# An attention kernel's first pair of heads: order of its constants, angles and products, and squares of the decay tables

### What is the reference?

```python
x = x + layernorm(attn(layernorm(x)))      # 16 heads, complex q, k, v of 64 numbers, D = 256, N = 512
x = x + layernorm(ffn(layernorm(x)))       # 768 hidden, weights of 8 bits, silu(gate) * up

def attn(x):
    q, k, v = cproj(x, Wq), cproj(x, Wk), cproj(x, Wv)             # complex
    qr, kr = q * exp(1j * t * om), k * exp(1j * t * om)            # rotation by angles t * om
    E = exp(clip(-mu * |i - j|, -30, 0))                           # decay table of a head
    s = real(qr @ conj(kr).T);  qn = sum |q|^2;  kn = sum |k|^2
    V = sigma^2 / (2 mu) * (1 - E^2) + eta^2 + gamma^2
    maha = max(qn + E^2 * kn - 2 E * s, 0) / V
    A = softmax(causal(coef * log1p(maha / nu) - DH / 2 * log V))
    return concat(real(A @ v), imag(A @ v)) @ Wo
```

### Which lines change?

The power (-1/2) of x's variance is taken on GpSimd ahead of the whole turns of the first angles, x is turned on TensorE ahead of the sum of these angles, and the first sines move behind the logarithms on ScalarE. VectorE's steps for the heads' constants (`NCO`, `v_t3`, the copy of `nco`) stand in one run ahead of the first rotations. The first two loads of decay tables bring one table of a head and not two: the squared table comes from `square_decay`, a Square on ScalarE with scale -0.5 of the table of -2E, for four heads, and GpSimd waits for `e2_act` and not for the load. The written-out orders of the first pair's and the second pair's work on the four engines change, with other numbers of `keep_busy`.

```diff
@@ -58,7 +58,7 @@
 ABS, SOFT, T0, T1, T2, T3, INV, COEF = 43, 16, 32, 33, 34, 35, 39, 50
 PAR = 7
 
-V_EXP, V_E, V_LN, V_TABLES, V_NCO = 8, 16, 19, 30, 34
+V_EXP, V_E, V_LN, V_TABLES, V_NCO = 8, 16, 19, 34, 32
 
 
 def build(nc, x_d, wqkv_d, wo_d, omega_d, par_d, wg_d, wu_d, wd_d, out_d):
@@ -203,6 +203,7 @@
         ang_rdy = [sem(f"ang_rdy{k}") for k in range(OWN + ROPES - 1)]
         ang_pe = [sem(f"ang_pe{k}") for k in range(OWN + ROPES - 1)]
         phase_act = [sem(f"phase_act{k}") for k in range(OWN + ROPES - 1)]
+        e2_act = sem("e2_act")
         sin_act = [sem(f"sin_act{k}") for k in range(OWN + ROPES - 1)]
         wqk_hi = sem("wqk_hi")
         wqk_lo = sem("wqk_lo")
@@ -408,8 +409,8 @@
             for k in range(2):
                 sp.dma_start(vec_rows(k), (v_e, v_e2)[k]).then_inc(vec_out[0], 16)
             sp.wait_ge(vec_out[0], 32)
-            first_tables(0, 0, 2)
-            first_tables(1, 0, 2)
+            first_tables(0, 0, 1)
+            first_tables(1, 0, 1)
             sp.wait_ge(wqk_lo, 2)
             sp.wait_ge(wv_lo, 1)
             load_weights(2)
@@ -476,9 +477,9 @@
             pool.wait_ge(om_in, 16)
             pool.tensor_scalar(om2[:, :], om[:, 0:OWN + ROPES - 1], 1.0 / (2 * math.pi), None, ALU.mult).then_inc(om_pool, 1)
             pool.wait_ge(om_pool, 1)
-            whole_turns(pool, 0)
             pool.wait_ge(x_ln, 3)
             pool.tensor_tensor(rstd[:, :], rstd[:, :], mhalf[:, :], ALU.pow).then_inc(x_root, 1)
+            whole_turns(pool, 0)
 
             pool.wait_ge(x_norm, NT)
             for m in range(2):
@@ -529,22 +530,21 @@
                 pool.wait_ge(wqk_lo, 3 + m)
 
             c1 = counts(1)
-            pool.wait_ge(x_tr, KT)
-            whole_turns(pool, 3)
+            whole_turns(pool, 4)
             pool.wait_ge(x_tr, KT)
             whole_turns(pool, 2)
+            whole_turns(pool, 3)
+            first_low_qk(0)
             whole_turns(pool, 1)
             low_v(0)
-            first_low_qk(0)
             first_low_qk(1)
             pool.wait_ge(sq_act, c0[4] + 4)
             pool.tensor_tensor(sq[:, 1, 0, :], sq[:, 1, 0, :], sq[:, 1, 1, :], ALU.add).then_inc(sum_pool, 1)
-            whole_turns(pool, 4)
-            pool.wait_ge(ang_rdy[4], 2)
+            pool.wait_ge(sum_pool, c0[2] + 2)
             first_real(0, 1)
             first_real(0, 0)
             first_real(1, 0)
-            pool.wait_ge(first_tab[0][0], 32)
+            pool.wait_ge(e2_act, 1)
             decay_norm(c0, 0, 0, 0)
             pool.wait_ge(ek_pool, c0[8] + 1)
             first_real(1, 1)
@@ -552,24 +552,24 @@
             decay_norm(c0, 0, 2, 0)
             low_v(1)
             decay_norm(c0, 0, 3, 0)
-            pool.wait_ge(ek_pool, c0[8] + 4)
-            rotated(c1, 1, 0, 1, 0)
+            pool.wait_ge(e2_act, 2)
             decay_norm(c0, 1, 0, 0)
             pool.wait_ge(ek_pool, c0[8] + 5)
             rotated(c1, 1, 0, 0, 0)
             decay_norm(c0, 1, 1, 0)
             pool.wait_ge(ek_pool, c0[8] + 6)
+            rotated(c1, 1, 0, 1, 0)
+            sum_squares(c1, 0)
+            decay_norm(c0, 1, 2, 0)
+            decay_norm(c0, 1, 3, 0)
+            pool.wait_ge(ek_pool, c0[8] + 8)
             rotated(c1, 1, 0, 1, 1)
             rotated(c1, 1, 0, 0, 1)
-            sum_squares(c1, 0)
-            decay_norm(c0, 1, 2, 0)
             sum_squares(c1, 1)
             pool.wait_ge(sum_pool, c1[2] + 2)
             rotated(c1, 1, 1, 0, 0)
-            decay_norm(c0, 1, 3, 0)
-            pool.wait_ge(ek_pool, c0[8] + 8)
             rotated(c1, 1, 1, 0, 1)
-            pool.wait_ge(first_tab[1][0], 32)
+            pool.wait_ge(e2_act, 3)
             decay_norm(c1, 0, 0, 1)
             decay_norm(c1, 0, 1, 1)
             pool.wait_ge(ek_pool, c1[8] + 2)
@@ -786,52 +786,54 @@
                     mm(bank[:, :], ident[:, :], tokens, start=True, stop=True)
 
             c1 = counts(1)
-            keep_busy(2, py)
-            sum_angles(pe, 0)
+            keep_busy(3, py)
             for j in range(NT):
                 x_turn(j)
-            pe.wait_ge(ang_rdy[0], 3)
-            keep_busy(2, py)
+            sum_angles(pe, 0)
             first_project(0, 0)
             first_project(0, 1)
             first_project(1, 0)
             first_project(1, 1)
+            pe.wait_ge(ang_rdy[0], 3)
+            keep_busy(2, py)
+            spread_constants()
+            sum_angles(pe, 2)
+            first_norm_q()
+            first_norms_k()
             sum_angles(pe, 1)
-            sum_angles(pe, 2)
-            first_norms_k()
-            spread_constants()
-            first_norm_q()
             sum_angles(pe, 4)
+            pe.wait_ge(qb_dve, c0[1] + 1)
+            keep_busy(2, py)
             scores(c0, 0, 0, 0)
             scores(c0, 0, 0, 1)
-            pe.wait_ge(kn_act, c0[2] + 2)
-            project(c1, 1, 0, 0)
-            project(c1, 1, 0, 1)
-            scores(c0, 0, 0, 2)
-            sum_angles(pe, 3)
-            scores(c0, 0, 0, 3)
-            project(c1, 1, 1, 0)
-            project(c1, 1, 1, 1)
             pe.wait_ge(ang_rdy[2], 3)
             pe.wait_ge(ang_rdy[4], 3)
             values(c0, 0, 0)
+            pe.wait_ge(kn_act, c0[2] + 2)
+            project(c1, 1, 0, 0)
+            scores(c0, 0, 0, 2)
+            project(c1, 1, 0, 1)
+            scores(c0, 0, 0, 3)
             scores(c0, 0, 1, 0)
+            sum_angles(pe, 3)
             scores(c0, 0, 1, 1)
-            pe.wait_ge(qb_dve, c0[1] + 1)
-            keep_busy(3, py)
+            keep_busy(1, py)
+            project(c1, 1, 1, 0)
             scores(c0, 0, 1, 2)
             pe.wait_ge(ang_rdy[1], 3)
             pe.wait_ge(ang_rdy[3], 3)
             values(c0, 0, 1)
+            keep_busy(1, py)
+            project(c1, 1, 1, 1)
+            scores(c0, 0, 1, 3)
+            keep_busy(8, py)
+            norms_k(c1)
             turn(c0, 0, 0)
-            norms_k(c1)
-            scores(c0, 0, 1, 3)
-            keep_busy(2, py)
+            turn(c0, 0, 1)
             norm_q(c1)
-            turn(c0, 0, 1)
             scores(c1, 1, 0, 0)
             scores(c1, 1, 0, 1)
-            keep_busy(1, py)
+            keep_busy(2, py)
             scores(c1, 1, 0, 2)
 
             def last_turn(c, hh, n):
@@ -1051,6 +1053,10 @@
                 rope_sine(k)
                 rope_cosine(k)
 
+            def square_decay(g, hh):
+                act.wait_ge(first_tab[g][0], 32)
+                act.activation(tabs[g][:, 3 * hh + E2_T, :], tabs[g][:, 3 * hh + E_T, :], ACT.Square, scale=-0.5).then_inc(e2_act, 1)
+
             def x_high(kt):
                 act.wait_ge(x_tr, kt + 1)
                 act.activation(xt[:, kt, 0, :], pp[kt][:, :], ACT.Copy).then_inc(x_hi, 1)
@@ -1058,10 +1064,8 @@
             act.wait_ge(p_dve, V_EXP)
             a_step(act.activation(v_e, v_e, ACT.Exp))
             first_high(1)
-            rope_sine(0)
             x_high(0)
             x_high(1)
-            rope_cosine(0)
 
             def first_square(z, r):
                 act.wait_ge(proj, counts(0)[4] + 2 * z + r + 1)
@@ -1112,52 +1116,57 @@
 
             c0 = counts(0)
             c1 = counts(1)
+            phases(act, 2)
             act.wait_ge(p_dve, V_LN)
             a_step(act.activation(v_t3, v_vn, ACT.Ln))
             a_step(act.activation(v_lnv, v_v, ACT.Ln))
+            first_high(2)
+            high_qk(1)
             first_square(0, 0)
-            first_high(2)
-            phases(act, 1)
-            high_qk(1)
+            rope_sines(0)
             first_square(0, 1)
             first_square(1, 0)
             first_square(1, 1)
-            phases(act, 2)
+            high_v(1)
             phases(act, 4)
+            square_decay(0, 0)
+            phases(act, 1)
             rope_sines(2)
-            rope_sines(1)
             act.wait_ge(nco_dve, 1)
             keep_norm_k(c0, 0, 0)
-            high_qk(2)
+            square_decay(0, 1)
+            square_decay(1, 0)
+            rope_sines(1)
             keep_norm_k(c0, 0, 1)
             rope_sines(4)
             phases(act, 3)
+            log(c0, 0, 0, 0)
             square(c1, 0, 0)
-            high_v(1)
             square(c1, 0, 1)
-            log(c0, 0, 0, 0)
             log(c0, 0, 1, 0)
             log(c0, 0, 2, 0)
+            high_qk(2)
             log(c0, 0, 3, 0)
+            log(c0, 1, 0, 0)
+            rope_sines(3)
             square(c1, 1, 0)
-            rope_sines(3)
             exp(c0, 0, 0)
-            keep_values(c0, 0, 0)
             square(c1, 1, 1)
             exp(c0, 0, 1)
             exp(c0, 0, 2)
-            log(c0, 1, 0, 0)
+            exp(c0, 0, 3)
+            keep_values(c0, 0, 0)
+            exp(c0, 1, 0)
             log(c0, 1, 1, 0)
-            keep_turned(c0, 0, 0)
             keep_values(c0, 0, 1)
             log(c0, 1, 2, 0)
             keep_norm_k(c1, 1, 0)
```

(118 more changed lines are left out.)

### What did one profiled run look like?

One profiled execution on the slowest core, in us unless ns is written; L12 is line 12 of the kernel. 1 busy time (PEld: TensorE's weight loads), 2 busy tenths in 40 slices (PEclk: granted clock), 3 DMA queues, 4 the chain that ended last, 5 costly groups with the idle time before them and its releaser, 6 DMA issues.

```text
span 300.2 us, 4902 instructions; the slowest of 8 cores (279.5 to 300.2 us)
## 1 busy us (share of the span) xinstructions
PE 280.6 (93%) x1446; PEld 218.0 (73%) x1446; DVE 235.1 (78%) x549; ACT 212.3 (71%) x444; POOL 201.6 (67%) x200
## 2 busy tenths in 40 slices
PE   2997999999999999999999999999999999998990
PEld 1462667556897789688968896888789779866980
DVE  3699496985896988798879887989999897386445
ACT  4793696986868766866686678668968979716641
POOL 4779359675896867687769876887899770012461
PEclk9999688888888888888888888889999999999996
DMA  6349969419851575059006990650080010000002
GB/s 155 126 59 126 219 48 75 125 69 275 234 180 49 109 241 183 30 112 302 10 1 144 254 338 1 144 173 0 9 236 4 0 36 3 0 2 1 0 2 71
DMA packets 13499, 31.13 MB, mean 104 GB/s; under 512 B 1072, under 2 KB 2336, under 8 KB 13472
## 3 DMA queue, kind: packets, MB, share of 16 engines
q1 hardware_dynamic: 12816, 28.44, 39.0%
q0 software_dynamic: 464, 2.36, 2.4%
q10 hardware_dynamic: 192, 0.01, 0.0%
HBM read 27.01 MB, written 3.79 MB: 103 GB/s over the span
## 4 chain that ended last, share of the span: by engine, by line
PE 66%; DMA 12%; DVE 7%; SPq 4%; ACT 4%; issue 3%; POOL 2%; POOLq 0%; DVEq 0%; ACTq 0%
PE pa L683 11%; PE py L749 11%; PE ps L726 10%; PE po L761 9%; PE pp L714 6%; DMA rope_d<-xn 5%; PE pp L738 5%; DMA vec_d<-vec 5%; PE pa L694 2%; SPq L389 2%; PE pa L702 2%; DMA w_raw<-wqkv 1%; PE pa L899 1%; PE ps L899 1%; PE py L786 1%
## 5 line engine op out<-in xcount | busy, mean ns | idle before, releaser
L502 POOL TENSOR_TENSOR qk<-rm 64x512 f32<-64x512 f32 x56 | 77.7, 1387 | 11.5 <-DVE rm L1314 8.1
L511 POOL TENSOR_TENSOR ek<-tabs,kn 128x512 f32<-128x512 f32 (+1 forms) x64 | 56.4, 887 | 30.8 <-DVE lg L1409 15.0
L1415 DVE CUSTOM_DVE_ANT_0 lg<-lg,tabs,nco 128x512 f32<-128x512 f32 (+1 forms) x64 | 54.2, 867 | 1.7 <-DMA tabs<-vec_d 1.5
L683 PE MATMUL pa<-xt,wt 128*128 128x512 f32 x168 | 53.8, 462 | 0.0
L726 PE MATMUL ps<-qk 128*128 128x512 f32 (+3 forms) x128 | 51.9, 495 | 0.7 <-DVE lg L1409 0.6
L749 PEld LDWEIGHTS py<-pt,vt 128*128 128x128 f32 x280 | 42.3, 212 | 5.6 <-ACT pt L1106 1.9
L749 PE MATMUL py<-pt,vt 128*128 128x128 f32 x280 | 45.0, 297 | 1.0 <-ACT pt L1106 1.0
L683 PEld LDWEIGHTS pa<-xt,wt 128*128 128x128 f32 x168 | 34.9, 213 | 10.3 <-issue 4.2
L1400 DVE TENSOR_TENSOR ps<-ps,tabs 128x512 f32<-128x512 f32 (+1 forms) x64 | 31.5, 494 | 10.7 <-PE ps L726 9.9
L1106 ACT ACTIVATE pt<-pp 128x512 f32<-128x512 f32 (+3 forms) x57 | 24.9, 437 | 18.8 <-PE pp L738 18.4
L1314 DVE TENSOR_TENSOR rm<-pa,tabs 128x512 f32<-128x512 f32 x56 | 36.5, 679 | 0.9 <-ACT sq L1076 0.7
(11 more groups left out here) (227 smaller groups left out, 453.9 us busy)
## 6 DMA issues: line engine op xcount, KB each, us to landing
tabs<-vec_d SPq DMA_DIRECT2D x6, 1536.0 KB, 12.3
w_raw<-wqkv SPq DMA_DIRECT2D x7, 768.0 KB, 12.9
tabs<-rope_d SPq DMA_DIRECT2D x6, 512.0 KB, 7.3
tabs<-vec_d SPq DMA_DIRECT2D x4, 512.0 KB, 12.6
wot<-wo SPq DMA_DIRECT2D x8, 256.0 KB, 5.9
rope_d<-rope_w SPq DMA_DIRECT2D x7, 256.0 KB
tabs<-vec_d SPq DMA_DIRECT2D x4, 256.0 KB, 12.1
w_raw<-wqkv SPq DMA_DIRECT2D x3, 256.0 KB, 5.8
```

What stands on the lines that cost most here:

```text
L502: pool.tensor_tensor(qk[part * DH:(part + 1) * DH, g % 2, z * HH + hh, :], rm[row, 2 * part, :], rm[row, 2 * part + 1, :], ALU.add if part ...
L511: pool.tensor_tensor(ek[:, n % 2, 0:w], tab(par, hh, E2_T, w), kn[:, hh, 0:w], ALU.mult).then_inc(ek_pool, 1)
L683: last = mm(pa[r][:, :], wproj(g, z, kt, a, r * P, (r + 1) * P), xt[:, kt, b, :], start=(n == 0), stop=(n == 3 * KT - 1))
L1415: dve.tensor_tensor_reduce(lg[:, hh, at(n)], lg[:, hh, at(n)], tab(g % 2, hh, T3_T, w), head_nco(g, hh, 0), 3e38, ALU.add, ALU.min, nmax[: ...
```

### How long did it take before?

| | |
|---|---|
| time, median of 3 (lowest, highest) | 300.68 us (300.37, 301.45) |
| the profiled execution's own time, its span on the slowest core (core 6) | 302.08 us, 300.2 us |
| spans of the eight cores | 297.4, 299.0, 279.5, 283.7, 279.7, 282.6, 300.2, 297.7 us |
| their mean granted TensorE clock | 0.881, 0.887, 0.985, 0.983, 0.982, 0.984, 0.879, 0.879 |
| busy on core 6 | TensorE 280.6, VectorE 235.1, ScalarE 212.3, GpSimd 201.6 us |
| core 6, 24 to 32 us: TensorE busy, granted clock | 6.32 of 8 us, 0.98 |
| core 6, 32 to 40 us: TensorE busy, VectorE busy, granted clock | 8.00 of 8 us, 3.63 of 8 us, 0.59 |
| core 6, 40 to 48 us and 48 to 56 us: granted clock | 0.86, 0.81 |
| core 6, 0 to 75 us: busy | TensorE 66.14, VectorE 55.27, ScalarE 55.04, GpSimd 51.69 us |
| core 6, 100 to 125 us: TensorE busy, granted clock | 25.00 of 25 us, 0.81 |

### What was expected?

Bound: the first pair's chain from angles and constants to first score until 40 us, then VectorE; TensorE in later pairs. Gross 8.5 us less 3 us for waits left 5.5 us: 295.2 us, between 291.3 and 299.8 us.

### Faster or slower?

Faster: a run takes 6.3% less time than it did.

The kernel after took 281.63 us (281.05 to 282.04), against 300.52 us (300.25 to 301.45) for the kernel before beside it: ratio 0.9365, interval 0.9338 to 0.9391, 18.9 us less. Repeated unchanged beside those, the kernel after took 282.83 us against 287.25 us: ratio 0.985, interval 0.979 to 0.990, or 4.4 us less.

The account below looks back on a forecast made before the run.

Parts of the forecast that it names:

- 5.5 us off 300.68 us: Whole kernel: 8.5 us gross gain less 3 us for waits that come up behind, giving 295.2 us.
- a first pair that ends earlier moves the end by about as much: Slowest core: TensorE is busy all through the later pairs, so time won in the first pair shortens the whole.
- The projections about 3 us earlier: First pair, TensorE: projections, starting at 16.54 us behind the angles, start about 3 us earlier as x no longer needs those.
- The rotations still near 19.5 us: First pair, VectorE: rotations do not follow the projections, since their sines now come after the logarithms; start near 19.5 us.
- The first score 7 us earlier: First pair: constants done while ScalarE makes sines; VectorE's 4.24 us idle and four steps, about 3 us, leave the path.
- The wait of 1.52 us for the third table would end: Decay loads: tables 1 MB shorter should also end the 1.52 us wait for the last table.
- 3 us taken off for waits behind: Deduction from 8.5 us gross, as GpSimd and ScalarE have nearly as much to do between 40 and 70 us.
- The squares holding up GpSimd: Rival: squared tables delay GpSimd's first product by more than the 7 us won, giving 302 us; slower overall 0.09.
- the forecast 0.58: ScalarE: four added squares of 0.58 us each, 2.3 us, counted against the gain.
- One table load fell away: ScalarE: one table load of 1.28 us falls away, set against the time of the four squares.

### Why was the prediction wrong?

The forecast was 5.5 us off 300.68 us, thus 295.2 us; the time was 281.63 us. The main cause of the 18.9 us is the granted clock of TensorE in the later pairs. In the kernel before, four of eight cores ran at 0.81 from 42 to 43 us until about 202 us, and did 263 products in 50 us where cores at 1.00 did 297; these four took 297.4 to 300.2 us, the others 279.5 to 283.7 us. In the kernel after all eight ran the later pairs at 1.00 and took 278.3 to 279.9 us. About 14 of the 18.9 us are this; the change itself, against executions of the kernel before at full clock, is worth 4.4 us (ratio 0.985, interval 0.979 to 0.990).

The step that failed is the first one: "a first pair that ends earlier moves the end by about as much". It took the speed of the later pairs as given. (At like clock, from core to core of the kernel after, it holds: thirteen cores of two executions ended 245.1 us behind their first score, all within 0.1 us.) The rows for it were in view: four cores with a mean clock of 0.88 beside four at 0.98, 0.81 in the stretches from 48 us on, and 17 us between the medians of the two groups. A forecast had to ask whether the first pair's idle time and the fall to 0.50 have to do with the 0.81 that follows 3 to 6 us behind the return from it, and to give that case a time near the four quick cores' spans. The table of spans already put it at 280 to 284 us.

What brings 0.81 is only partly settled. Filling TensorE's idle time at 28 to 30 us in the kernel before, in one of two runs with two products more behind the first scores, left 1 execution of 22 at 295 us or more, where the kernel before beside them had 10 of 30 (25 of 57 in all). That the long ones are the low clock is on record: all 21 such executions of the kernel before whose clocks were recorded have two to six cores with a mean clock of 0.81 to 0.89, and the 32 shorter ones none under 0.96. So in this order of work that idle time is nearly always behind it. It is not enough by itself: 4 us of idle time put into the kernel after, with the fall to 0.50 on seven of eight cores, gave one long execution of 12, and idle time at an earlier place one of 6. Two of 18 are far fewer than 25 of 57, so the order of the work, or where in it the idle time lies, has a part too. What has to come together stays open.

The Trainium skill ("TensorE: Matmul & The Clock Gate", Part 1, "Seeing it yourself") tells of a current limit that takes a die to 13/16 of the clock, 0.81, once three of its cores run dense matmuls. The level agrees with the trace of the kernel before, 0.81. The group does not: the low cores were pairs of neighbours, in most long executions one pair alone. That dense products on all cores are enough for it does not agree either: after the change eight cores were each 49 of 50 us busy at 1.00.

The other steps, inside the first pair:

- The projections about 3 us earlier: right, 13.29 us for 16.54 us, since x no longer waits for the first angles.
- The rotations still near 19.5 us: they came at 21.28 us. The sines for them, now behind the logarithms, ended only at 20.70 us. The rest is that VectorE copies the constants ahead of them and waited 1.25 us for a product that stood behind fills (products without use) of 1.88 us on TensorE.
- The first score 7 us earlier: it was about 4 us, at 33.2 to 34.3 us for 36.6 to 38.6 us on the eight cores. The wait for the last angles shrank from 4.24 to 1.12 us, but a term was left out: right ahead of the first score stand new fills of 1.88 us. With these and the fills ahead of the constants taken out the first score came about 2 us earlier still, at 30.9 to 32.2 us on seven cores.
- The wait of 1.52 us for the third table would end: mis-sized, and mistaken for a side effect; one core of eight still waited 1.23 us after. At like clock the gain hangs on it. With the squared tables loaded again in the new order, the first score stayed early, three cores waited 3.6 to 4.2 us for the third table, and the time was 287.88 us, as before the change. The short loads alone in the old order gave about half (285.0 us, two executions); there the two slowest cores waited 2.8 and 3.9 us for the next weights at about 70 us, a wait that the new order does not have. Only both together bring the whole gain.
- 3 us taken off for waits behind: about right. The two cores of the kernel before at full clock that waited for no table ended 242.2 and 242.9 us behind their first score, those of the kernel after 245.1 us. But that 4.4 us at like clock stand near the forecast 5.5 us is in part luck: on those two cores only about 1 us was won (279.5 and 279.7 us before, 278.3 to 278.9 us on six of the seven such cores after), and the rest is the waits of the slowest cores.
- The squares holding up GpSimd: it did not happen. ScalarE waited 2.35 us for a table ahead of one square (0.63 us each, for the forecast 0.58), but GpSimd's first product of a squared table and the norms started at 28.95 us for 35.85 us before. One table load fell away, as forecast.

### What carries over to other kernels?

When cores of one program differ in granted clock, forecast two times, one for each clock, before any sum of waits; the slowest core decides the metric, and a change that takes idle time from TensorE early on may move the clock of all that follows. When an early path is shortened, look for the load that the work then meets: shortening the path without the load gave nothing here (287.88 us), shortening the load alone about half (285.0 us), and both together 4.4 us (282.83 us). Where a load's landing differs from core to core, it sets the slowest core even if some cores never wait for it.

### What did the runs show of the hardware?

- The clock of 0.81 held on cores 0, 1, 6 and 7 from 42 to 43 us until about 202 us, while cores 2 to 5 ran the same program at 1.00. The four cores entered and left it within 2 us of each other, and it ended with TensorE still busy all the time (10.00 of 10 us from 200 to 210 us on core 0).
- The low clock came by pairs of neighbouring cores: in all 21 long executions of the kernel before with clocks on record the low cores were one, two or three of the pairs 0 and 1, 2 and 3, 4 and 5, 6 and 7, and the other cores kept 0.93 or more.
- A stretch at 0.50 with its return cost nothing that shows at the end in the old order: the kernel before with the idle time filled took as long (ratios 0.999 and 1.001) as without, at like clock. In the new order, with 4 us of idle time ahead of the first score, it cost 1.3 to 2.9 us: seven cores with it ended 246.6 to 248.2 us behind their first score, the one without 245.3 us.
- The same loads landed at different times on the cores of one execution: with the long loads some cores waited up to 4.2 us for the third table and others not at all, and their spans differed by 6.8 us (279.2 to 286.0 us), part of it the fall to 0.50 behind the wait.
